# Order of TensorE's work in the attention stage: where the transposes of x and the state's products stand, with two banks for z

## The chip, the cores and the metric

The kernel runs on one core of a Trainium2 chip. The metric is the device time of one execution in microseconds (us); the kernel before was timed in three runs, and one more execution was taken with the profiler on.

## The reference, cut to what matters

The input x is 8 x 512 x 128 in float32. Each row of 128 is normalised to xn. Two branches use xn, and both are added to x.

```python
v = xn @ Wv * (1 - DECAY)                       # DECAY = 0.99
k, q = sigmoid(xn @ Wk + bk), sigmoid(xn @ Wq + bq)
# in blocks of 128 tokens, 4 to a batch:
a = einsum('bntd,bnsd->bnts', q, k) * decays    # inside a block, lower triangle
y = einsum('bnts,bnsv->bntv', a, v)
y2 = (q times the decayed sum of k^T v over the earlier blocks) * decays[:, :1]
attention = (y + y2) @ Wo
ffn = (silu(xn @ wg.T) * (xn @ wu.T)) @ wd.T    # hidden 384, int weights / 127
out = x + attention + ffn
```

## The kernel before, in words

The program is written out by hand for five engines, each with its own list of instructions, joined by semaphores. There is no planner: the order on each engine is the order of the calls in its block. The work goes batch by batch, eight batches (b = 0 to 7) of T = 512 tokens, that is NB = 4 blocks of 128.

**Attention stage.** For batch b TensorE does this: `transpose_xn` (L460) turns the four blocks of xn into ps_t; `keys_queries` (L464 to L467) makes ps_k and then ps_q by three products each in the one-pass float32r type, from a high and a low part of the transposed x; `k_tokens` (L477) turns three blocks of k back into token order; `scores` (L483) makes k times q for each block; `key_values` (L491) makes k^T x of three blocks in ps_kv; `attend` (L499) multiplies xn with the masked scores into ps_z; `add_state` (L507) adds the state's product with the decayed q into the same ps_z. The last four but the transposes are in plain float32, and the trace has two TensorE records for each of their products: `scores` is x8, `key_values` and `add_state` are x6, `attend` is x8. The transposes have one record each (x4, x3).

**Who feeds it.** ScalarE rounds ps_t to xT_hi (L239), makes kT and qT by a sigmoid (L243, L249), scales the turned k (k_tok, L253), copies ps_kv to kv (L259) and rounds ps_z to z_hi (L265). VectorE normalises (L338, L343, L351), makes the low part of x (L356), masks the scores (L360), and makes the low part of z (L365). GpSimd makes rstd (L198, L200), the decayed q (q_state, L206) and the running state (L210, L213). In the first passes ScalarE and VectorE also prepare the FFN weights (L269, L275, L369). `total_low` (L514) sums whether a low part of these weights is needed; VectorE turns it into `exact` (L421), and TensorE loads it into a register (L602) and branches on it ahead of the last batch's attention.

The loop of TensorE before (L589 to L602) is, for b = 0 to 6:

```python
k_tokens(b); scores(b); transpose_xn(b + 1); key_values(b); attend(b)
keys_queries(b + 1); add_state(b)
```

So between the last product of `keys_queries(b + 1)` and `scores(b + 1)`, which waits for qT, there stand `add_state(b)` and `k_tokens(b + 1)`. `attend(b)` waits for z_lo of batch b - 1 (L497), as there is one bank ps_z.

**Hidden layer.** `hidden_layer` (L517 to L578) first finishes batch 7: `k_tokens`, `scores`, `gate_up(0, 0)`, `key_values`, `attend`, `gate_up(0, 1)`, `add_state`. Then for each batch it interleaves the gate and up products (L520, L523), `down` (ps_kv, L520 and L523), `add_attention` (L537 to L539) and `transpose_out` (L548). Each `gate_up` is four float32r products of 512 columns. In ScalarE's list, `silu_gate` (L280), `high_h` (L284) and `copy_oT` (L291) follow; in VectorE's, `hidden` (L375), `low_h` (L380) and `residual` (L387).

Of the kernel before, what the change touches and what calls it, by code (L numbers as in the profile page):

```python
# [7 lines left out]
F32 = mybir.dt.float32  # L8
# [11 lines left out]
def build(nc, x, attn_w, ffn_w, decay, out):  # L20
# [10 lines left out]
    with ExitStack() as ctx:  # L31
# [39 lines left out]
        xT_lo = sb("xT_lo", [P, B, T], F32R)  # L71
        qT = sb("qT", [P, T])
        kT = sb("kT", [P, T])
        q_state = sb("q_state", [P, LB * P])
        k_tok = sb("k_tok", [P, LB, P])
        att = sb("att", [P, NB, P])
        kv = sb("kv", [P, LB, P])
        state = sb("state", [P, LB - 1, P])
        z_hi = sb("z_hi", [P, B, T], F32R)
        z_lo = sb("z_lo", [P, B, T], F32R)  # L80
        silu_g = sb("silu_g", [P, NH, T])
# [5 lines left out]


        ps_t = psum("ps_t")
        ps_s = psum("ps_s")  # L90
        ps_k = psum("ps_k")
        ps_q = psum("ps_q")
        ps_kt = psum("ps_kt")
        ps_a = psum("ps_a")
        ps_kv = psum("ps_kv")
        ps_z = psum("ps_z")
        gate_bank = [ps_t, ps_k, ps_kt]
        up_bank = [ps_s, ps_q, ps_a]
        ps_o, ps_y = ps_kv, ps_z

        x_loaded = [sem(f"x{b}_loaded") for b in range(B)]
        attn_w_loaded = sem("attn_w_loaded")
# [82 lines left out]
        @block.gpsimd  # L185
        def _(pool):
            nc.gpsimd.memset(identity[:], 0.0).then_inc(blank_ready, 1)
            nc.gpsimd.memset(ones[:], 1.0)
            nc.gpsimd.memset(eps[:], EPS)
            nc.gpsimd.memset(minus_half[:], -0.5).then_inc(consts_ready, 1)  # L190
            pool.wait_ge(blank_ready, 1)
            nc.gpsimd.affine_select(out=identity[:], in_=identity[:], compare_op=ALU.not_equal, fill=1.0,
                                    base=0, pattern=[[-1, P]], channel_multiplier=1).then_inc(identity_ready, 1)

            def rsqrt_var(b):
                blocks = slice(b * NB, (b + 1) * NB)
                pool.wait_ge(mean_var_ready, b + 1)
                nc.gpsimd.tensor_tensor(var_eps[:, blocks], mean_var[:, blocks, 1], eps[:], ALU.add).then_inc(var_eps_ready, 1)  # L198
                pool.wait_ge(var_eps_ready, b + 1)
                nc.gpsimd.tensor_tensor(rstd[:, blocks], var_eps[:, blocks], minus_half[:], ALU.pow).then_inc(rstd_ready, 1)  # L200

            def decay_q(b):
                pool.wait_ge(q_ready, b + 1)
                if b > 0:
                    pool.wait_ge(z_psum_ready, b)
                nc.gpsimd.tensor_tensor(q_state[:], qT[:, P:T], q_dec, ALU.mult).then_inc(q_state_ready, 1)  # L206

            def sum_state(b):
                pool.wait_ge(kv_ready, b + 1)
                nc.gpsimd.tensor_tensor(state[:, 0], kv[:, 0], kv[:, 1], ALU.add).then_inc(state_ready, 1)  # L210
                for n in range(1, LB - 1):
                    pool.wait_ge(state_ready, b * (LB - 1) + n)
                    nc.gpsimd.tensor_tensor(state[:, n], state[:, n - 1], kv[:, n + 1], ALU.add).then_inc(state_ready, 1)  # L213

            def low_h(b, c):
                pool.wait_ge(h_hi_ready, b * NH + c + 1)
                nc.gpsimd.tensor_tensor(h_lo[:, c], h[:, c], h_hi[:, c].bitcast(F32),  # L217
                                        ALU.subtract).then_inc(h_lo_ready[c], 1)

            pool.wait_ge(consts_ready, 1)  # L220
            rsqrt_var(0)
            rsqrt_var(1)
            pool.wait_ge(decay_loaded, 16)
            for b in range(B):
                decay_q(b)
                if b + 2 < B:
                    rsqrt_var(b + 2)
                sum_state(b)
            for b in range(B - 1):
                low_h(b, 1)  # L230

        @block.scalar
        def _(act):
# [21 lines left out]

            def copy_kv(b):
                act.wait_ge(kv_psum_ready, b + 1)
                for n in range(LB):
                    last = nc.scalar.activation(kv[:, n], ps_kv[:, n * P:(n + 1) * P], ACT.Copy,  # L259
                                                scale=float(DECAY ** (-P * n)))  # L260
                last.then_inc(kv_ready, 1)

            def high_z(b):
                act.wait_ge(z_psum_ready, b + 1)
                nc.scalar.copy(z_hi[:, b], ps_z[:]).then_inc(z_hi_ready, 1)  # L265

            def high_ffn(m):
                act.wait_ge(ffn_w_loaded[m], 16)
# [31 lines left out]
            act.wait_ge(decay_loaded, 16)  # L300
            sigmoid_k(0)
            sigmoid_q(0)
            for b in range(B):
                if b > 0:
                    high_z(b - 1)
                decay_k_tok(b)
                if b < B - 1:
                    high_xT(b + 1)
                    copy_kv(b)
                    if b < 3:  # L310
                        high_ffn(b)
                    if 1 <= b < 4:
                        sum_low_ffn(b - 1)
                    sigmoid_k(b + 1)
                    sigmoid_q(b + 1)
            silu_gate(0, 0)
            copy_kv(B - 1)
            silu_gate(0, 1)
            high_h(0, 0)
            high_z(B - 1)  # L320
# [13 lines left out]
        def _(dve):  # L334
# [27 lines left out]

            def low_z(b):
                dve.wait_ge(z_hi_ready, b + 1)
                nc.vector.tensor_tensor(z_lo[:, b], ps_z[:], z_hi[:, b].bitcast(F32), ALU.subtract).then_inc(z_lo_ready, 1)  # L365

            def low_ffn(m):
                dve.wait_ge(ffn_hi_ready, m + 1)
# [34 lines left out]
            norm_aggregate(2)  # L403
            dve.wait_ge(decay_loaded, 16)
            for b in range(B):
                if b > 0:
                    low_z(b - 1)
                mask_att(b)
                if b + 3 < B:
                    norm_stats(b + 3)  # L410
                if b + 1 < B:
                    low_xT(b + 1)
                if b + 3 < B:
                    norm_aggregate(b + 3)
                if b + 2 < B:
                    norm_apply(b + 2)
                if b < 3:
                    low_ffn(b)
                if b == 4:
                    dve.wait_ge(lo_total_ready, 1)  # L420
                    nc.vector.tensor_scalar(exact[:], ps_s[0:1, 0:1], 0.0, None, ALU.is_equal).then_inc(exact_ready, 1)  # L421
            hidden(0, 0)
            hidden(0, 1)
            low_h(0, 0)
# [24 lines left out]
        def _(pe):  # L449
            def warm_up(n):  # L450
                for _ in range(n):
                    nc.tensor.matmul(ps_s[:, 0:P], identity[:], identity[:], start=True, stop=True)

            def cols(n):
                return slice(n * P, (n + 1) * P)
# [17 lines left out]

            def k_tokens(b):
                pe.wait_ge(k_ready, b + 1)
                for n in range(LB):
                    last = nc.tensor.transpose(ps_kt[:, cols(n)], kT[:, cols(n)], identity[:])  # L477
                last.then_inc(k_tok_psum_ready, 1)
# [7 lines left out]
            def key_values(b):  # L486
                pe.wait_ge(k_tok_ready, b + 1)
                if b == 0:
                    pe.wait_ge(wvo_lo_ready, 1)
                for n in range(LB):  # L490
                    last = nc.tensor.matmul(ps_kv[:, cols(n)], k_tok[:, n], xn[:, b % XN, n], start=True, stop=True)  # L491
                last.then_inc(kv_psum_ready, 1)

            def attend(b):
                pe.wait_ge(att_ready, b + 1)
                if b > 0:
                    pe.wait_ge(z_lo_ready, b)  # L497
                for n in range(NB):
                    nc.tensor.matmul(ps_z[:, cols(n)], xn[:, b % XN, n], att[:, n], start=(n == 0), stop=False)  # L499

            def add_state(b):
                pe.wait_ge(q_state_ready, b + 1)
                pe.wait_ge(kv_ready, b + 1)
                for n in range(LB):
                    if n >= 1:
                        pe.wait_ge(state_ready, b * (LB - 1) + n)
                    last = nc.tensor.matmul(ps_z[:, cols(n + 1)], kv[:, 0] if n == 0 else state[:, n - 1],  # L507
                                            q_state[:, cols(n)], start=False, stop=(n == LB - 1))
                last.then_inc(z_psum_ready, 1)

            def total_low():
                for m in range(3):
                    pe.wait_ge(lo_sum_ready, m + 1)
                    last = nc.tensor.matmul(ps_s[0:1, 0:1], lo_sum[:, m:m + 1], ones[:], start=(m == 0), stop=(m == 2))  # L514
                last.then_inc(lo_total_ready, 1)

            def hidden_layer(with_lo):  # L517
# [35 lines left out]
                scores(b)  # L553
                gate_up(0, 0)
                key_values(b)
                attend(b)
                gate_up(0, 1)
                add_state(b)
                for b in range(B):
                    gate_up(b, 2)  # L560
                    if b > 0:
# [25 lines left out]
            pe.wait_ge(qk_lo_ready, 1)  # L587
            keys_queries(0)
            for b in range(B - 1):  # L589
                k_tokens(b)  # L590
                scores(b)
                transpose_xn(b + 1)
                key_values(b)
                attend(b)
                keys_queries(b + 1)
                add_state(b)
                if b == 3:
                    pe.wait_ge(consts_ready, 1)
                    total_low()
                if b == B - 3:  # L600
                    pe.wait_ge(exact_ready, 1)
                    fits = pe.value_load(exact[0:1, 0:1], min_val=0, max_val=1)  # L602
# [35 lines left out]
```

## Time and profile before

| | us |
|---|---|
| median of 3 runs (lowest, highest) | 110.84 (110.69, 111.53) |
| the profiled execution's own time | 110.73 |
| its span, first to last instruction | 108.9 |
| PE busy | 96.4 (88% of the span) |
| DVE busy | 67.6 (62%) |
| ACT busy | 65.9 (60%) |
| POOL busy | 35.3 (32%) |

PE is TensorE's matmuls, PEld its weight loads, DVE is VectorE, ACT is ScalarE, POOL is GpSimd. The time of the execution holds 1.8 us beyond the span. The records of matmuls overlap, as each is shown with a modelled end: the distance from one start to the next is what a product costs TensorE. The chain of work that ended last is built from such ends, one piece behind the other, so its pieces can be added.

### The profile page before, as it was taken

To read this page: it belongs to the slowest core of one execution; us is meant where nothing else is said; L and a number is where in the kernel's file an instruction comes from. 1 tells how busy PE (TensorE), PEld (TensorE's weight loads), DVE (VectorE), ACT (ScalarE), POOL (GpSimd) and SP (SyncE) were. 2 spreads that over 40 slices of the span, in tenths; PEclk is the share of its full clock that TensorE was granted. 3 is DMA by queue.
4 is the path that set the end of the run, shared out by engine and by line. 5 is a ranking of instruction groups with operands and counts; after the bars stand their busy time and mean duration, and the time that the engine had idled before them with its cause. 6 is when DMAs were issued, how large, how long until landed. Compare 5 with 4: busy or idle time off the path is not lost.

```text
span 108.9 us, 1639 instructions
## 1 busy us (share of the span) xinstructions
PE 96.4 (88%) x562; PEld 80.9 (74%) x562; DVE 67.6 (62%) x176; ACT 65.9 (60%) x135; POOL 35.3 (32%) x56
## 2 busy tenths in 40 slices
PE   4929999999999999999999979797998979797830
PEld 4918598989898989898986767575766767585410
DVE  0258869888896877570557566756747565755720
ACT  3402557797978667666977565758476565758220
POOL 2040473747475647424234040220404040220000
PEclk9996799999999999999999999999999999999997
DMA  3999700000000000000000003030300203030212
GB/s 56 323 332 298 171 0 3 6 0 0 0 0 9 0 0 0 0 0 6 3 0 0 0 0 96 0 96 0 97 5 20 77 3 96 0 96 0 84 36 78
DMA packets 9193, 5.43 MB, mean 50 GB/s; under 512 B 352, under 2 KB 8928, under 8 KB 9184
## 3 DMA queue, kind: packets, MB, share of 16 engines
q1 hardware_dynamic: 8896, 4.79, 15.7%
q10 hardware_dynamic: 288, 0.53, 1.9%
q8 instruction: 5, 0.08, 0.3%
q14 instruction: 4, 0.03, 0.1%
HBM read 3.21 MB, written 2.10 MB: 49 GB/s over the span
## 4 chain that ended last, share of the span: by engine, by line
PE 74%; ACT 8%; DVE 8%; DMA 4%; issue 2%; POOL 1%; DVEq 0%; POOLq 0%
PE ps_a L483 7%; PE ps_kv L520 7%; PE ps_z L499 7%; PE ps_kv L523 5%; PE ps_kv L491 5%; PE ps_z L507 5%; DVE h_lo L380 4%; ACT oT L291 4%; PE ps_t L460 4%; DMA x_all<-in_x 4%; ACT h_hi L284 3%; PE ps_kt L477 2%; PE ps_k L465 2%; PE ps_k L467 2%; PE ps_k L464 2%; PE ps_q L464 2%
## 5 line engine op out<-in xcount | busy, mean ns | idle before, releaser
L217 POOL TENSOR_TENSOR h_lo<-h,h_hi 128x512 fp32r<-128x512 f32 x7 | 9.1, 1298 | 31.1 <-ACT h_hi L284 31.1
L284 ACT CAST h_hi<-h 128x512 fp32r<-128x512 f32 x24 | 14.8, 617 | 0.4 <-DVE h L375 0.4
L380 DVE TENSOR_TENSOR h_lo<-h,h_hi 128x512 fp32r<-128x512 f32 x17 | 11.6, 686 | 5.2 <-ACT h_hi L284 5.2
L520 PE MATMUL ps_kv<-h_lo,ffn_hi 128*128 128x512 f32 x24 | 10.6, 441 | 4.2 <-DVE h_lo L380 4.2
L206 POOL TENSOR_TENSOR q_state<-qT,decay_t 128x384 f32<-128x384 f32 x8 | 8.0, 1001 | 10.5 <-ACT qT L249 10.5
L351 DVE TENSOR_SCALAR xn<-x_all,mean_var,rstd 128x128 f32<-128x128 f32 x32 | 10.0, 374 | 1.8 <-POOL rstd L200 1.8
L365 DVE TENSOR_TENSOR z_lo<-ps_z,z_hi 128x512 fp32r<-128x512 f32 x8 | 5.5, 690 | 8.8 <-ACT z_hi L265 8.8
L239 ACT CAST xT_hi<-ps_t 128x512 fp32r<-128x512 f32 x8 | 4.7, 586 | 9.3 <-PE ps_t L460 9.3
L520 PEld LDWEIGHTS ps_kv<-h_lo,ffn_hi 128*128 128x128 f32 x24 | 4.5, 187 | 7.8 <-DVE h_lo L380 7.0
L338 DVE BATCH_NORM_STATS2 stats<-x_all 128x6 f32<-128x128 f32 x32 | 6.9, 279 | 4.9 <-DMA x_all<-in_x 4.9
L375 DVE SCALAR_TENSOR_TENSOR h<-ps_q,silu_g 128x512 f32<-128x512 f32 x8 | 5.5, 692 | 6.9 <-ACT silu_g L280 6.9
L280 ACT ACTIVATE silu_g<-ps_k 128x512 f32<-128x512 f32 x8 | 4.8, 598 | 7.8 <-PE ps_k L523 7.8
L523 PE MATMUL ps_kv<-h_hi,ffn_hi 128*128 128x512 f32 x24 | 9.5, 395 | 0.0
L375 DVE SCALAR_TENSOR_TENSOR h<-ps_s,silu_g 128x512 f32<-128x512 f32 x8 | 5.5, 692 | 6.1 <-ACT silu_g L280 6.1
L243 ACT ACTIVATE kT<-ps_k,attn_f 128x512 f32<-128x512 f32 x8 | 5.5, 690 | 6.2 <-PE ps_k L467 6.1
L483 PE MATMUL ps_a<-qT,kT 128*128 128x128 f32 x64 | 8.8, 281 | 0.3 <-ACT qT L249 0.3
L280 ACT ACTIVATE silu_g<-ps_t 128x512 f32<-128x512 f32 x8 | 4.8, 598 | 6.6 <-PE ps_t L523 6.5
L499 PE MATMUL ps_z<-att,xn 128*128 128x128 f32 x64 | 8.5, 275 | 0.0
L200 POOL TENSOR_TENSOR rstd<-var_eps,minus_half 128x4 f32<-128x4 f32 x8 | 8.1, 1017 | 0.6
L483 PEld LDWEIGHTS ps_a<-qT,kT 128*128 128x128 f32 x64 | 7.7, 191 | 0.6 <-ACT qT L249 0.5
L499 PEld LDWEIGHTS ps_z<-att,xn 128*128 128x128 f32 x64 | 7.8, 192 | 0.0
L291 ACT COPY oT<-ps_kv 128x512 f32<-128x512 f32 (+1 forms) x9 | 4.8, 540 | 4.3 <-PE ps_kv L523 4.3
(101 smaller groups left out, 240.9 us busy)
## 6 DMA issues: line engine op xcount, KB each, us to landing
x_all<-in_x SPq DMA_DIRECT2D x8, 256.0 KB, 5.8
out_y<-y_out SPq DMA_DIRECT2D x7, 256.0 KB, 2.3
ffn_int<-in_ffn_w SPq DMA_DIRECT2D x3, 192.0 KB, 5.5
attn_f<-in_attn_w ACTq DMA_DIRECT2D x1, 257.0 KB, 3.4
decay_t<-in_decay ACTq DMA_DIRECT2D x1, 256.5 KB, 4.4
out_y<-y_out SPq DMA_DIRECT2D x2, 128.0 KB, 3.0
```

Of the source, the lines that this page charges most:

```text
L200: nc.gpsimd.tensor_tensor(rstd[:, blocks], var_eps[:, blocks], minus_half[:], ALU.pow).then_inc(rstd_ready, 1)
L217: nc.gpsimd.tensor_tensor(h_lo[:, c], h[:, c], h_hi[:, c].bitcast(F32), ALU.subtract).then_inc(h_lo_ready[c], 1)
L280: nc.scalar.activation(silu_g[:, c], gate_bank[c][:], ACT.Silu, scale=SCALE).then_inc(silu_ready, 1)
L284: nc.scalar.copy(h_hi[:, c], h[:, c]).then_inc(h_hi_ready, 1)
L291: nc.scalar.copy(oT[:, cols], ps_o[:, cols]).then_inc(oT_ready, 1)
L351: nc.vector.tensor_scalar(xn[:, b % XN, n], x_all[:, at, :], mean_var[:, at, 0:1], rstd[:, at:at + 1], ALU.subtract, ALU.mult).then_inc(xn ...
L375: nc.vector.scalar_tensor_tensor(h[:, c], up_bank[c][:], SCALE * SCALE, silu_g[:, c], ALU.mult, ALU.mult).then_inc(h_ready, 1)
L380: nc.vector.tensor_tensor(h_lo[:, c], h[:, c], h_hi[:, c].bitcast(F32), ALU.subtract).then_inc(h_lo_ready[c], 1)
L483: last = nc.tensor.matmul(ps_a[:, cols(n)], kT[:, cols(n)], qT[:, cols(n)], start=True, stop=True)
L499: nc.tensor.matmul(ps_z[:, cols(n)], xn[:, b % XN, n], att[:, n], start=(n == 0), stop=False)
L520: nc.tensor.matmul(bank[:], ffn_hi[:, m, cols(c)], lo, start=start, stop=False)
L523: return nc.tensor.matmul(bank[:], ffn_hi[:, m, cols(c)], hi, start=False, stop=stop)
```

## The change

TensorE's loop becomes, for b = 1 to 6: `transpose_xn(b + 1)`, `k_tokens(b)`, `scores(b)`, `key_values(b)`, `add_state(b - 1)`, `attend(b)`, `keys_queries(b + 1)`. For b = 0 the transposes of x stay behind the scores, and there is no `add_state`. In `hidden_layer`, `add_state(6)` stands between `key_values(7)` and `attend(7)`, and a wait for z_lo of batch 6 stands ahead of the first `gate_up(0, 2)`. q_state, kv and state get two buffers, and z two banks (ps_z0, ps_z1); the bank ps_s goes, and gate and up products are spread over the banks anew. `total_low` moves from the end of pass 3 to pass 4, behind `key_values(4)`, and writes into a free column of ps_kt. On ScalarE `high_z(b - 1)` moves from the head of pass b behind `copy_kv(b)`. On VectorE `low_z(b - 1)` moves from the head of pass b behind `norm_apply(b + 2)`, and `norm_stats(b + 3)` behind it.

```diff
-        gate_bank = [ps_t, ps_k, ps_kt]
-        up_bank = [ps_s, ps_q, ps_a]
-        ps_o, ps_y = ps_kv, ps_z
+        z_bank = [ps_z0, ps_z1]
+        gate_bank = [ps_t, ps_kt, ps_a]
+        up_bank = [ps_k, ps_q, ps_z0]
+        ps_o, ps_y = ps_kv, ps_z1
...
             def decay_q(b):
                 pool.wait_ge(q_ready, b + 1)
-                if b > 0:
-                    pool.wait_ge(z_psum_ready, b)
-                nc.gpsimd.tensor_tensor(q_state[:], qT[:, P:T], q_dec, ALU.mult).then_inc(q_state_ready, 1)
+                if b > 1:
+                    pool.wait_ge(z_psum_ready, b - 1)
+                nc.gpsimd.tensor_tensor(q_state[:, b % 2], qT[:, P:T], q_dec, ALU.mult).then_inc(q_state_ready, 1)
...
             def copy_kv(b):
                 act.wait_ge(kv_psum_ready, b + 1)
+                if b > 1:
+                    act.wait_ge(z_psum_ready, b - 1)
...
-            for b in range(B):
+            for b in range(B - 1):
+                decay_k_tok(b)
+                high_xT(b + 1)
+                copy_kv(b)
                 if b > 0:
                     high_z(b - 1)
-                decay_k_tok(b)
-                if b < B - 1:
-                    high_xT(b + 1)
-                    copy_kv(b)
-                    if b < 3:
-                        high_ffn(b)
-                    if 1 <= b < 4:
-                        sum_low_ffn(b - 1)
-                    sigmoid_k(b + 1)
-                    sigmoid_q(b + 1)
+                if b < 3:
+                    high_ffn(b)
+                if 1 <= b < 4:
+                    sum_low_ffn(b - 1)
+                sigmoid_k(b + 1)
+                sigmoid_q(b + 1)
+            decay_k_tok(B - 1)
             silu_gate(0, 0)
             copy_kv(B - 1)
+            high_z(B - 2)
             silu_gate(0, 1)
...
             for b in range(B):
+                mask_att(b)
+                if b + 1 < B:
+                    low_xT(b + 1)
+                if b == 4:
+                    dve.wait_ge(lo_total_ready, 1)
+                    nc.vector.tensor_scalar(exact[:], ps_kt[0:1, LB * P:LB * P + 1], 0.0, None, ALU.is_equal).then_inc(exact_ready, 1)
+                if b + 2 < B:
+                    norm_apply(b + 2)
                 if b > 0:
                     low_z(b - 1)
-                mask_att(b)
                 if b + 3 < B:
                     norm_stats(b + 3)
-                if b + 1 < B:
-                    low_xT(b + 1)
-                if b + 3 < B:
                     norm_aggregate(b + 3)
-                if b + 2 < B:
-                    norm_apply(b + 2)
...
             def k_tokens(b):
                 pe.wait_ge(k_ready, b + 1)
+                if b == 5:
+                    pe.wait_ge(exact_ready, 1)
...
             def attend(b):
                 pe.wait_ge(att_ready, b + 1)
-                if b > 0:
-                    pe.wait_ge(z_lo_ready, b)
+                if b > 1:
+                    pe.wait_ge(z_lo_ready, b - 1)
...
                 scores(b)
                 gate_up(0, 0)
                 key_values(b)
+                add_state(b - 1)
                 attend(b)
                 gate_up(0, 1)
                 add_state(b)
+                pe.wait_ge(z_lo_ready, b)
...
             for b in range(B - 1):
+                if b > 0:
+                    transpose_xn(b + 1)
                 k_tokens(b)
                 scores(b)
-                transpose_xn(b + 1)
+                if b == 0:
+                    transpose_xn(b + 1)
                 key_values(b)
+                if b == 4:
+                    pe.wait_ge(consts_ready, 1)
+                    total_low()
+                if b > 0:
+                    add_state(b - 1)
                 attend(b)
                 keys_queries(b + 1)
-                add_state(b)
-                if b == 3:
-                    pe.wait_ge(consts_ready, 1)
-                    total_low()
```

## Rows read from the trace of the kernel before

**Rows 1.** The page's slices: granted TensorE clock in 40 equal slices, in tenths.
```profile
PEclk9996799999999999999999999999999999999997
```

**Rows 2.** Chain that ended last, pass 2 (start us, us, what).
```profile
23.53 0.67 PE ps_z L507 x6
24.20 0.33 PE ps_kt L477 x3
24.53 0.94 PE ps_a L483 x8
25.47 0.44 PE ps_t L460 x4
25.90 0.67 PE ps_kv L491 x6
26.57 0.89 PE ps_z L499 x8
...
28.64 0.23 PE ps_q L467
```

**Rows 3.** Timeline, from the projections of batch 2 to its scores (start, duration).
```profile
22.87 0.69 ACT L243 ACTIVATE kT<-ps_k,attn_f 128x512 f32<-128x512 f32 x1
...
23.13 0.40 PE L467 MATMUL ps_q<-xT_lo,qk_hi 128*128 128x512 f32 x1
...
23.57 0.69 ACT L249 ACTIVATE qT<-ps_q,attn_f 128x512 f32<-128x512 f32 x1
...
24.31 0.97 PEld L483 LDWEIGHTS ps_a<-qT,kT 128*128 128x128 f32 x8
...
24.36 1.10 PE L483 MATMUL ps_a<-qT,kT 128*128 128x128 f32 x8
```

**Rows 4.** Chain that ended last, projection and scores of batch 0.
```profile
10.67 0.43 PE ps_k L464
...
12.86 0.70 ACT qT L249
...
13.60 1.16 PE ps_a L483 x8
```

**Rows 5.** Chain that ended last, around the sum of the low parts.
```profile
34.88 0.22 PE ps_s L514 x6
35.10 0.48 PE ps_kt L477 x3
35.58 0.89 PE ps_a L483 x8
```

**Rows 6.** Timeline, ScalarE in passes 1 and 2.
```profile
21.75 0.52 ACT L269 CAST ffn_hi<-ffn_int 128x384 fp32r<-128x384 int32 x1
...
22.58 0.21 ACT L275 ACTIVATION_READ_ACCUMULATOR lo_abs<-ffn_lo 128x1 f32 x1
...
24.23 0.59 ACT L265 CAST z_hi<-ps_z 128x512 fp32r<-128x512 f32 x1
...
24.72 0.59 ACT L253 ACTIVATE k_tok<-ps_kt,decay_t 128x384 f32<-128x384 f32 x1
```

**Rows 7.** Timeline, what leads to xn of batch 2 in pass 0.
```profile
14.93 1.01 POOL L200 TENSOR_TENSOR rstd<-var_eps,minus_half 128x4 f32<-128x4 f32 x1
...
15.23 0.59 ACT L239 CAST xT_hi<-ps_t 128x512 fp32r<-128x512 f32 x1 [1.21 <-PE ps_t L460]
...
16.25 0.67 DVE L356 TENSOR_TENSOR xT_lo<-ps_t,xT_hi 128x512 fp32r<-128x512 f32 x1
...
17.13 1.32 DVE L351 TENSOR_SCALAR xn<-x_all,mean_var,rstd 128x128 f32<-128x128 f32 x4
```

**Rows 8.** Chain that ended last, from batch 7's scores to the first down product.
```profile
52.49 0.23 PE ps_t L520
...
57.51 0.44 PE ps_kv L520
```

**Rows 9.** Timeline, the first down product's weight load and what released it.
```profile
57.45 0.19 PEld L520 LDWEIGHTS ps_kv<-h_lo,ffn_hi 128*128 128x128 f32 x1 [0.38 <-DVE h_lo L380]
```

More of the change, by code:

```diff
@@ L73, in build @@
         kT = sb("kT", [P, T])
-        q_state = sb("q_state", [P, LB * P])
+        q_state = sb("q_state", [P, 2, LB * P])
         k_tok = sb("k_tok", [P, LB, P])
         att = sb("att", [P, NB, P])
-        kv = sb("kv", [P, LB, P])
-        state = sb("state", [P, LB - 1, P])
+        kv = sb("kv", [P, 2, LB, P])
+        state = sb("state", [P, 2, LB - 1, P])
         z_hi = sb("z_hi", [P, B, T], F32R)
@@ L89, in build @@
         ps_t = psum("ps_t")
-        ps_s = psum("ps_s")
+        ps_z0 = psum("ps_z0")
         ps_k = psum("ps_k")
@@ L95, in build @@
         ps_kv = psum("ps_kv")
-        ps_z = psum("ps_z")
-        gate_bank = [ps_t, ps_k, ps_kt]
-        up_bank = [ps_s, ps_q, ps_a]
-        ps_o, ps_y = ps_kv, ps_z
+        ps_z1 = psum("ps_z1")
+        z_bank = [ps_z0, ps_z1]
+        gate_bank = [ps_t, ps_kt, ps_a]
+        up_bank = [ps_k, ps_q, ps_z0]
+        ps_o, ps_y = ps_kv, ps_z1
         x_loaded = [sem(f"x{b}_loaded") for b in range(B)]
@@ L203, in decay_q @@
                 pool.wait_ge(q_ready, b + 1)
-                if b > 0:
-                    pool.wait_ge(z_psum_ready, b)
-                nc.gpsimd.tensor_tensor(q_state[:], qT[:, P:T], q_dec, ALU.mult).then_inc(q_state_ready, 1)
+                if b > 1:
+                    pool.wait_ge(z_psum_ready, b - 1)
+                nc.gpsimd.tensor_tensor(q_state[:, b % 2], qT[:, P:T], q_dec, ALU.mult).then_inc(q_state_ready, 1)
             def sum_state(b):
                 pool.wait_ge(kv_ready, b + 1)
-                nc.gpsimd.tensor_tensor(state[:, 0], kv[:, 0], kv[:, 1], ALU.add).then_inc(state_ready, 1)
+                nc.gpsimd.tensor_tensor(state[:, b % 2, 0], kv[:, b % 2, 0], kv[:, b % 2, 1], ALU.add).then_inc(state_ready, 1)
                 for n in range(1, LB - 1):
                     pool.wait_ge(state_ready, b * (LB - 1) + n)
-                    nc.gpsimd.tensor_tensor(state[:, n], state[:, n - 1], kv[:, n + 1], ALU.add).then_inc(state_ready, 1)
+                    nc.gpsimd.tensor_tensor(state[:, b % 2, n], state[:, b % 2, n - 1], kv[:, b % 2, n + 1],
+                                            ALU.add).then_inc(state_ready, 1)
             def low_h(b, c):
@@ L257, in copy_kv @@
                 act.wait_ge(kv_psum_ready, b + 1)
+                if b > 1:
+                    act.wait_ge(z_psum_ready, b - 1)
                 for n in range(LB):
-                    last = nc.scalar.activation(kv[:, n], ps_kv[:, n * P:(n + 1) * P], ACT.Copy,
+                    last = nc.scalar.activation(kv[:, b % 2, n], ps_kv[:, n * P:(n + 1) * P], ACT.Copy,
                                                 scale=float(DECAY ** (-P * n)))
@@ L264, in high_z @@
                 act.wait_ge(z_psum_ready, b + 1)
-                nc.scalar.copy(z_hi[:, b], ps_z[:]).then_inc(z_hi_ready, 1)
+                nc.scalar.copy(z_hi[:, b], z_bank[b % 2][:]).then_inc(z_hi_ready, 1)
             def high_ffn(m):
@@ L364, in low_z @@
                 dve.wait_ge(z_hi_ready, b + 1)
-                nc.vector.tensor_tensor(z_lo[:, b], ps_z[:], z_hi[:, b].bitcast(F32), ALU.subtract).then_inc(z_lo_ready, 1)
+                nc.vector.tensor_tensor(z_lo[:, b], z_bank[b % 2][:], z_hi[:, b].bitcast(F32), ALU.subtract).then_inc(z_lo_ready, 1)
             def low_ffn(m):
@@ L405, in _ @@
             for b in range(B):
+                mask_att(b)
[6 more added lines that the diff above has]
+                    norm_apply(b + 2)
                 if b > 0:
                     low_z(b - 1)
-                mask_att(b)
                 if b + 3 < B:
                     norm_stats(b + 3)
-                if b + 1 < B:
-                    low_xT(b + 1)
-                if b + 3 < B:
                     norm_aggregate(b + 3)
-                if b + 2 < B:
-                    norm_apply(b + 2)
                 if b < 3:
                     low_ffn(b)
-                if b == 4:
-                    dve.wait_ge(lo_total_ready, 1)
-                    nc.vector.tensor_scalar(exact[:], ps_s[0:1, 0:1], 0.0, None, ALU.is_equal).then_inc(exact_ready, 1)
             hidden(0, 0)
@@ L451, in warm_up @@
                 for _ in range(n):
-                    nc.tensor.matmul(ps_s[:, 0:P], identity[:], identity[:], start=True, stop=True)
+                    nc.tensor.matmul(ps_z1[:, 0:P], identity[:], identity[:], start=True, stop=True)
             def cols(n):
@@ L489, in key_values @@
                     pe.wait_ge(wvo_lo_ready, 1)
+                else:
+                    pe.wait_ge(kv_ready, b)
                 for n in range(LB):
@@ L495, in attend @@
                 pe.wait_ge(att_ready, b + 1)
-                if b > 0:
-                    pe.wait_ge(z_lo_ready, b)
+                if b > 1:
+                    pe.wait_ge(z_lo_ready, b - 1)
                 for n in range(NB):
-                    nc.tensor.matmul(ps_z[:, cols(n)], xn[:, b % XN, n], att[:, n], start=(n == 0), stop=False)
+                    nc.tensor.matmul(z_bank[b % 2][:, cols(n)], xn[:, b % XN, n], att[:, n], start=(n == 0), stop=False)
             def add_state(b):
@@ L506, in add_state @@
                         pe.wait_ge(state_ready, b * (LB - 1) + n)
-                    last = nc.tensor.matmul(ps_z[:, cols(n + 1)], kv[:, 0] if n == 0 else state[:, n - 1],
-                                            q_state[:, cols(n)], start=False, stop=(n == LB - 1))
+                    last = nc.tensor.matmul(z_bank[b % 2][:, cols(n + 1)], kv[:, b % 2, 0] if n == 0 else state[:, b % 2, n - 1],
+                                            q_state[:, b % 2, cols(n)], start=False, stop=(n == LB - 1))
                 last.then_inc(z_psum_ready, 1)
@@ L513, in total_low @@
                     pe.wait_ge(lo_sum_ready, m + 1)
-                    last = nc.tensor.matmul(ps_s[0:1, 0:1], lo_sum[:, m:m + 1], ones[:], start=(m == 0), stop=(m == 2))
+                    last = nc.tensor.matmul(ps_kt[0:1, LB * P:LB * P + 1], lo_sum[:, m:m + 1], ones[:], start=(m == 0), stop=(m == 2))
                 last.then_inc(lo_total_ready, 1)
```

## The prediction

> **What bounds the kernel now.** I read the page's shares first, then the chain that ended last in order of time, then the timeline of two passes with all engines. The shares say that TensorE is busy for 88% of the span, and the slices say that its granted clock is at nine tenths or more but in the fourth and fifth slice, 8.2 to 13.6 us, and in the last [rows 1]. The chain says more: through the whole attention stage it runs from one TensorE piece to the next with no other engine in it. One pass of it is 0.67 (state's products), 0.33 (k turned), 0.94 (scores), 0.44 (x turned), 0.67 (key-values), 0.89 (attend), and six projections from 27.46 to 28.87, 1.41 [rows 2]. The sum is 5.35 us. The first pass has no state's products behind it yet, and one pass has `total_low` in it; the others repeat this pattern.
>
> Two things in these pieces matter for a change of order. First, the pieces show no price for a change of kind. A record of a plain float32 product costs 0.67 / 6 = 0.112 in the key-values, which follow transposes, and again 0.67 / 6 in the state's products, which follow float32r projections; inside the long run of `attend` it is 0.89 / 8 = 0.111; a transpose is 0.33 / 3 = 0.44 / 4 = 0.11 wherever it stands [rows 2]. Second, one piece is too long: the scores take 0.94, where eight records at 0.111 are 0.89. The timeline says why. The last q projection starts at 23.13 and is over at 23.53; ScalarE's sigmoid of q runs 23.57 to 24.26; the first weight load of the scores starts at 24.31 [rows 3]. So the scores start 0.05 after qT is there: they are already waiting for ScalarE, and the chain hides it only because `k_tokens` ends at nearly the same moment. In pass 0, where nothing but three transposes stands in between, the chain does go through ScalarE: qT 12.86 to 13.56, scores over at 14.76 [rows 4]. That is 1.20 from the end of the sigmoid to the end of the scores. In pass 2 it is 25.47 - 24.26 = 1.21 [rows 2, 3]. The same latency holds with and without work in front. The one pass where the scores take 0.89 is the one with 0.22 of extra work ahead of them (`total_low`) [rows 5].
>
> So the path from the end of the q projection (P) to the end of the scores is fixed at 0.04 + 0.70 + 1.21 = 1.94 or so, whatever TensorE does meanwhile, as long as that is short enough. What TensorE does in that gap is free. Today it holds `add_state` and `k_tokens`, 0.67 + 0.33 = 1.00, and the gap ahead of the scores' own 0.89 is 1.94 - 0.89 = 1.05. It is filled all but 0.05.
>
> **The change part by part.** *The loop, b = 1 to 6.* The same 35 records and six projections are issued in each pass. What changes is what stands in the gap: `transpose_xn` (0.44) and `k_tokens` (0.33), 0.77 instead of 1.00. `add_state` (0.67) moves out of it to behind `key_values`, where TensorE is the bound, and the transposes of x (0.44) move in from there. A pass becomes 1.94 (P to the end of the scores) + 0.67 + 0.67 + 0.89 + 1.41 = 5.58 in place of 1.94 + 0.44 + 0.67 + 0.89 + 1.41 = 5.35. That is +0.23 for each of six passes: +1.38. TensorE will stand still some 0.28 ahead of the scores.
>
> *The last batch.* From P of batch 7 to the end of its scores the 1.94 holds again. In the hidden layer's head the list then has an `add_state(6)` more than before, +0.67, and nothing came out of it: before, that product lay in the gap behind `keys_queries(7)`, which now holds `k_tokens(7)` alone. +0.67 on the path. The register load and the branch stand in the same gap; before, `add_state(6)` ran over them, now they have the idle part of the gap, 1.05 - 0.33 = 0.72, and I cost them at 0 (bounds 0 to +0.3, for a branch that takes longer than that).
>
> *total_low.* Now 0.22, and the k transposes behind it 0.48 in place of 0.33, less the 0.05 that the scores then do not lose: 0.32 [rows 5]. Behind `key_values(4)` it lies on TensorE's bound part: 0.22 to 0.37, as the 0.15 may or may not follow it there, and no 0.05 comes back. I take 0.37, as the nearest row shows the 0.15: +0.05.
>
> *Second bank, second buffers, weaker waits.* They take away waits of `attend` on z_lo and of GpSimd on ps_z. No piece of the chain ends such a wait, so I cost it at 0. The order of grouping, as said, is worth 0.00 by the rows; its bound is 0.01 for each change of kind, three fewer in a pass (six before, three after), 21 in all: 0 to -0.2. I take 0.
>
> *ScalarE.* `high_z(b - 1)` now starts when `add_state(b - 1)` is done. In times of pass 2: scores over at 25.47, key-values 26.14, state 26.81, so the cast starts at 26.85. It holds the engine 0.49 (24.23 to 24.72), and in passes 1 and 2 the FFN cast, the sum and its read follow, 21.75 to 22.79, 1.04 [rows 6]: free at 28.38. The sigmoid of k can start 0.04 after its projections end, 26.81 + 0.89 + 0.71 + 0.04 = 28.45. It is in time by 0.07; if it were late, q would be late by as much. Bounds 0 to +0.3 in each of two passes; I take 0. Queued behind `high_z` are these and the sigmoids, and TensorE's transposes of k wait for them.
>
> *VectorE and GpSimd.* The transposes of x now need xn at P, earlier than before. The tightest is pass 0. rstd is ready at 15.94; xT_hi at 15.82; `low_xT` takes 0.67 from 15.85, and then `norm_apply(2)` 1.32, over at 17.85 [rows 7]. TensorE asks for the blocks from P on, which is one pass ahead of 23.53, at 18.18 [rows 2]. Even if it is late, the transposes have the 0.28 of the gap as slack. In later passes the order gives over 1 us. `low_z(b - 1)` slips to the end of the pass, but the second bank lets it: only `attend(b + 1)` waits for it. Cost 0.
>
> *Hidden layer's head.* The first `down` waited already for VectorE's h_lo (0.44 in place of 0.23, from 57.51) [rows 8, 9]. Afterwards VectorE and ScalarE have low_z(6) and high_z(6) to do there. With copy_kv(7) behind key-values, z(6) follows 0.67 later, low_z(6) is over some 0.7 after that, and `hidden(0, 0)` 0.6 later, while silu(0, 1) waits for `gate_up(0, 1)`, which moved by the same 0.67. So high_h, low_h and with them `down` slip with TensorE, and the stall of 0.21 stays: batch 7's scores, over at 52.49 before, are over at 53.9, and the first `down` goes from 57.51 to 59.6 [rows 8]. Bounds: -0.2 (the stall goes) to +0.6 (one VectorE operation more in front); I take 0. From there the chain is paced by oT, h_hi, h_lo and `down` as before.
>
> Sum: 1.38 + 0.67 + 0.05 = +2.1. On the profiled execution 110.73 + 2.1 = 112.8; the median of the runs lies 0.1 above that execution, so 112.9.
>
> The clock is a place where a rule speaks against the change. In the rows TensorE stays at the upper level from pass 1 to the end of the stage, with three and four transposes apart from each other in each pass [rows 1, 2]. The Trainium skill, TensorE: Matmul & The Clock Gate, Part 4 (PE-mode transpose), says that transposes do not keep the clock up as other matmuls do. By that rule seven transposes in a row with a stall behind them are a worse pattern than three and four apart. Nothing in the sum above hangs on it.
>
> **The rivals.** (1) *Changes of kind cost time after all* (the other side). Place: TensorE's array at each switch between transpose, float32 and float32r. 21 switches fewer; from 2.1 / 21 = 0.10 each, the change is not slower, and at 0.15 each it gives 110.8 + 2.1 - 3.2 = 109.8. For it: the modelled ends of matmuls might smear such a cost over the pieces, and the scores' 0.05 stands behind a switch. Against: starts and ends add up to the same 0.111 everywhere, the key-values stand behind the same switch without it, and it vanishes in the pass where qT is early. Half way, at 0.05 each, it would be 111.9. (2) *ScalarE becomes the bound* in the passes with FFN work, or the hidden layer's head loses a VectorE operation: +0.3 to +1.0, 113.2 to 113.9. For it is the margin of 0.07. (3) *The clock falls* in the stalls behind seven transposes. A projection took 0.43 at the lower level of 1.2 GHz against 0.23 at 2.4 [rows 2, 4], so one pass at the lower level would cost the part bound by TensorE, 3.64 x 0.2 / 0.23 = +3.1: 116.0, more if it recurs. The skill's rule on transposes, named above, would make this one likelier. Against it: in pass 0 a stall before the scores did not lower the clock [rows 1, 4]. (4) *The scores do not wait for qT* as I read it: then the order would be worth nothing either way and only total_low's 0.05 is left: 110.9.
>
> **How the numbers follow.** My forecast 0.74; rival 2 0.10; rival 3 0.02; rival 1 0.08, of which half at 0.1 or more for each switch; rival 4 0.06. A measurement tells about 1% here, that is 1.1 us: slower means over 111.95. Slower: 0.74 + 0.10 + 0.02 and a part of rival 1, 0.87. Same: rival 4 and a part of 1, 0.09. Faster: 0.04. The likeliest case alone spans 112.3 to 113.4, from -0.2 and the unknown of total_low and the switches to the two ScalarE delays. The range reaches down to rival 1's half way and up to rival 2: 111.7 to 113.8.
>
> **What would show it.** Right: the chain enters ScalarE's qT in each pass from b = 1 on; TensorE is idle about 0.28 ahead of L483's counterpart; a pass takes 5.58; the scores end 1.21 after the sigmoid of q; the key-values, state and attend pieces stay 0.67, 0.67, 0.89; the first `down` of the hidden layer comes 2.1 later, and the rest is as long as before. Wrong: passes of 5.35 or less, pieces shorter than 0.111 a record, no idle time before the scores, or a slice of the clock below nine tenths in the middle of the stage.

## The result, and the profile after

The changed kernel takes 113.12 us in the median of 4 runs (113.05 to 113.22), against 110.85 of 4 runs of the kernel before on the same chip: a ratio of 1.0194, 95% interval 1.0151 to 1.0237. The change makes the kernel slower; whether by 2%, the interval leaves open. The forecast was 112.9, within 111.7 to 113.8.

The page's slices of the granted clock, to be held against [rows 1]:

```profile
PEclk9995899999999999999999999999999999999999
```

The fourth and fifth slices are low in both kernels (0.6 and 0.7 before, 0.5 and 0.8 now), and from the sixth on the clock is at nine tenths or more, through the rest of the attention stage and behind it.

The chain that ended last, pass 2 and the start of pass 3 (start us, us, what); it answers to [rows 2]:

```profile
23.66 0.44 PE ps_t L464 x4
24.09 0.33 PE ps_kt L483 x3
...
24.43 1.16 PE ps_a L489 x8
25.59 0.67 PE ps_kv L499 x6
26.26 0.67 PE ps_z L515 x6
26.93 0.89 PE ps_z L507 x8
...
29.23 0.44 PE ps_t L464 x4
```

A pass is 29.23 - 23.66 = 5.57 where it was 5.35. The pieces for the state's products, the key-values and attend kept their 0.67, 0.67 and 0.89; only the scores are longer, 1.16 in place of 0.94. The timeline shows what they wait for; it answers to [rows 3]:

```profile
23.70 0.69 ACT L251 ACTIVATE qT<-ps_q,attn_f 128x512 f32<-128x512 f32 x1
...
24.43 0.97 PEld L489 LDWEIGHTS ps_a<-qT,kT 128*128 128x128 f32 x8 [0.25 <-ACT qT L251]
```

The weight loads stood idle for 0.25 ahead of this one and were released by the sigmoid of q (qT). From the end of that sigmoid, 24.39, to the end of the scores, 25.59, it is 1.20, the latency that the kernel before has too [rows 2, 3, 4].

The chain in pass 4 and at the first down product; it answers to [rows 5, 8]:

```profile
37.40 0.22 PE ps_kt L522 x6
37.62 0.87 PE ps_z L515 x6
...
59.59 0.45 PE ps_kv L528
```

`total_low` takes 0.22, and the state's products behind it take 0.87 in place of 0.67. The first down product starts 59.59 - 57.51 = 2.08 later than before. The span grew by 111.2 - 108.9 = 2.3; the 0.2 between lies behind the last compute. From the end of the chain's last y_out to the end of the span it is 4.0 where it was 3.8, and in the traces of the ten kernels below it is 3.5 to 4.2, so 0.2 is within what this stretch varies by.

### The profile page after: what moved, and what is told of

Its sections match the earlier page's. It is cut to its first block, busy times and chain, and to the rows that moved or that the text cites. A ratio compares the mean times of both kernels' runs of the same rounds, so it can differ in the third digit from the quotient of the medians.

```text
span 111.2 us, 1651 instructions
## 1 busy us (share of the span) xinstructions
PE 98.2 (88%) x562; PEld 80.6 (72%) x562; DVE 70.7 (64%) x176; ACT 66.1 (59%) x135; POOL 35.7 (32%) x56
## 4 chain that ended last, share of the span: by engine, by line
PE 72%; ACT 9%; DVE 7%; DMA 4%; issue 2%; POOL 1%; DVEq 0%; ACTq 0%; POOLq 0%
PE ps_a L489 8%; PE ps_kv L528 7%; PE ps_z L507 6%; PE ps_z L515 5%; PE ps_kv L531 5%; PE ps_kv L499 5%; DVE h_lo L385 4%; ACT oT L295 4%; PE ps_t L464 4%; DMA x_all<-in_x 4%; ACT h_hi L288 3%; PE ps_k L469 2%; PE ps_k L468 2%; PE ps_k L471 2%; PE ps_kt L483 2%
## 5 line engine op out<-in xcount | busy, mean ns | idle before, releaser
L356 DVE TENSOR_SCALAR xn<-x_all,mean_var,rstd 128x128 f32<-128x128 f32 x32 | 11.2, 410 | 2.0 <-POOL rstd L201 1.8
L365 DVE TENSOR_TENSOR att<-ps_a,decay_t 128x512 f32<-128x512 f32 x8 | 5.5, 686 | 8.2 <-PE ps_a L489 8.2
L489 PE MATMUL ps_a<-qT,kT 128*128 128x128 f32 x64 | 9.3, 288 | 0.4
L284 ACT ACTIVATE silu_g<-ps_kt 128x512 f32<-128x512 f32 x8 | 4.8, 598 | 7.8 <-PE ps_kt L531 7.8
L380 DVE SCALAR_TENSOR_TENSOR h<-ps_k,silu_g 128x512 f32<-128x512 f32 x8 | 5.5, 690 | 5.1 <-ACT silu_g L284 5.1
L263 ACT ACTIVATE kv<-ps_kv 128x128 f32<-128x128 f32 x24 | 4.9, 278 | 5.2 <-PE ps_kv L499 5.1
```

The costliest lines, as they stand in the source:

```text
L284: nc.scalar.activation(silu_g[:, c], gate_bank[c][:], ACT.Silu, scale=SCALE).then_inc(silu_ready, 1)
L356: nc.vector.tensor_scalar(xn[:, b % XN, n], x_all[:, at, :], mean_var[:, at, 0:1], rstd[:, at:at + 1], ALU.subtract, ALU.mult).then_inc(xn ...
L380: nc.vector.scalar_tensor_tensor(h[:, c], up_bank[c][:], SCALE * SCALE, silu_g[:, c], ALU.mult, ALU.mult).then_inc(h_ready, 1)
L489: last = nc.tensor.matmul(ps_a[:, cols(n)], kT[:, cols(n)], qT[:, cols(n)], start=True, stop=True)
```

## The experiments

Each kernel is compared with the kernel before in runs on the same chip. The median of the kernel before was 110.38 beside kernels 1 to 4, 110.61 beside 5, 6, 7 and 10, and 110.65 beside 8 and 9, so a difference of some tenths is read from the traces alone. The changed kernel itself did not run beside them: its 113.12 belongs to 110.85.

**1. The state's products back in the gap.** The changed kernel with this edit (and `add_state(b - 1)` gone from the hidden layer's head):

```diff
-                if b > 0:
-                    transpose_xn(b + 1)
                 k_tokens(b)
...
-                if b > 0:
-                    add_state(b - 1)
                 attend(b)
                 keys_queries(b + 1)
+                add_state(b)
+                if b + 2 < B:
+                    transpose_xn(b + 2)
```

> The changed kernel, but the state's products of batch b stand again right behind the projections of batch b + 1, with the transposes of x and of k behind them. Theory (the gap between the q projection and the scores, 1.05 us, costs nothing to fill; what is moved out of it is paid in full): the gap now holds 0.67 + 0.44 + 0.33 = 1.44, more than 1.05, so TensorE never stands still and a pass is its own work, 5.30 in place of 5.57 (changed) and 5.35 (before). Less 0.27 for six passes and less 0.67 at batch 7: 2.3 us under the changed kernel, 110.8, equal to the kernel before within 0.4. Rival (grouping the float32 products matters): this order has one change of kind more in a pass than the changed kernel, so it would be at or above 113.1. Rival (second bank or the new order on VectorE and ScalarE costs the time): those are kept here, so it would stay at 113.1.

Measured: 112.41 (before: 110.38), ratio 1.0181 (1.0115 to 1.0247). My theory missed by 1.6, and by more against the kernel before: this one is 2.0 over it, where I expected them equal. The chain of this kernel, one pass:

```profile
25.00 0.91 PE ps_a L489 x8
25.91 0.02 issue
25.93 0.70 DVE att L365
...
26.68 1.16 PE ps_z L507 x8
```

The wait for qT is gone, as foreseen, but a pass takes 5.67, as the chain now leaves TensorE for VectorE. There is a second gap: from the end of the scores, 25.91, to the end of attend, 27.84, it is 1.93, as the chain goes through VectorE's mask (att), so 1.93 - 0.89 = 1.04 of other work is free there. Here only the key-values (0.67) stand in it. In the kernel before, the transposes of x stand there too, 0.44 + 0.67 = 1.11 [rows 2]. That is the theory from here on: with G1 the work between the q projection and the scores and G2 the work between the scores and attend, a pass is 3.19 (scores 0.89, attend 0.89, projections 1.41) + the larger of 1.05 and G1 + the larger of 1.04 and G2.

Batch 7 did not give its 0.67 back either. From the end of its scores to the first down product it is 5.50 here (53.91 to 59.41), against 5.71 in the changed kernel (53.88 to 59.59) and 5.02 before. The chain leaves TensorE there for kv, z_hi, h, h_hi and h_lo.

**2. The transposes of x behind the scores.** Only the state's products stay moved:

```diff
-                if b > 0:
-                    transpose_xn(b + 1)
                 k_tokens(b)
                 scores(b)
-                if b == 0:
-                    transpose_xn(b + 1)
+                transpose_xn(b + 1)
```

> The changed kernel, but the transposes of x stand behind the scores again in every pass; only the state's products stay moved. Theory: the gap holds k_tokens alone, 0.33 of 1.05; a pass is 1.94 + 0.44 + 0.67 + 0.67 + 0.89 + 1.41 = 6.02, 0.44 more than the changed kernel's, six times: +2.6, 115.8. TensorE stands idle some 0.7 ahead of the scores. Rival (it is the place of the transposes of x that cost the changed kernel its time): at or under 113.1.

Measured: 115.22, ratio 1.0426 (1.0363 to 1.0488). Its chain:

```profile
30.50 0.70 ACT qT L251
...
31.24 1.16 PE ps_a L489 x8
...
36.51 0.70 ACT qT L251
```

A pass is 6.01 (30.50 to 36.51), and the chain goes through the sigmoid of q itself. The time is 0.6 under what I expected, with the kernel before 0.47 faster in these runs too; the pass is as foreseen. So the state's products alone lose 0.66 a pass (5.35 to 6.01), and the transposes of x, moved up on top of that, win 0.44 (6.01 to 5.57). Neither is a price of its own: kernel 1 has the transposes of x moved up without the state's products, and it loses 0.32 (5.35 to 5.67).

**3 and 4. Needless work in the first gap.** Ahead of the transposes of k, whose results are unchanged:

```diff
+                for _ in range(2):   # 5 in the other kernel
+                    nc.tensor.transpose(ps_kt[:, cols(LB)], identity[:], identity[:])
```

> The changed kernel with two needless transposes of the identity ahead of each batch's transposes of k (their result is read by nobody). Theory: 0.22 of work in a gap with 0.28 left costs nothing in passes 1 to 6 and 7, and 0 to 0.05 in pass 0: 113.1, the piece of the chain in front of the scores gone. Rival (TensorE's sum of work sets the time): +0.22 eight times, 114.9.

> As the one with two, with five needless transposes, 0.55. Theory: the gap then holds 0.77 + 0.55 = 1.32 against 1.05, +0.27 in six passes, and up to 0.35 and 0.16 in batches 0 and 7: +1.6 to +2.1 over the changed kernel, 114.7 to 115.2. Rival (sum of work): +0.55 eight times, 117.5. Together with the one with two it fixes where the free part ends: between 0.22 and 0.55 of extra work.

Measured: 113.11 with two, 114.75 (114.41 to 115.65) with five. One pass of each, two first:

```profile
29.80 0.22 PE ps_kt L483 x2
...
30.35 0.95 PE ps_a L491 x8
```

```profile
31.49 0.55 PE ps_kt L483 x5
...
32.36 0.89 PE ps_a L491 x8
33.26 0.72 PE ps_kv L501 x6
```

The 0.22 came out of the scores' wait, 1.16 to 0.95, and the time stayed; a pass is 5.57 as in the changed kernel. With 0.55 the wait is gone, 0.89, and the rest is paid: 1.6 over the kernel with two, and 5.88 a pass. The key-values' 0.72 is 0.05 longer than their records. The timeline points to a third wait, for k_tok: it is over at 32.98, and their weight loads start at 33.04. It has less time when the scores follow the turned k at once.

**5. Needless work in the second gap.** Kernel 1 with three such transposes between `key_values` and `attend`, in passes 1, 2, 3, 5 and 6:

> The kernel with the state's products back in the gap (112.4), with three needless transposes of the identity between key_values and attend in passes 1, 2, 3, 5 and 6. New theory: there is a second gap, from the end of the scores to the start of attend, some 1.04 us, set by VectorE's masking; key_values alone, 0.67, leaves 0.37 of it empty. 0.33 of extra work there costs nothing: 112.4, and the piece in which the chain goes through VectorE is gone or nearly gone. Rival (that kernel is slow because of its changes of kind or its sum of work): +0.33 five times, 114.1.

Measured: 112.53 (112.32 to 113.63), with the chain back on TensorE:

```profile
31.86 0.71 PE ps_kv L499 x6
32.58 0.33 PE ps_kt L609 x3
32.91 0.90 PE ps_z L507 x8
```

0.33 of work more, attend 0.90 in place of 1.16 behind VectorE, a pass of 5.68: the second gap is real, and free to fill.

**6. More changes of kind.** Kernel 1 with the transposes of x one by one between the state's products:

> The kernel with the state's products back in the gap (112.4), with the transposes of x put one by one between the state's products: four changes between float32 product and transpose more in each of six passes, 24 in all, with the same work, at a place where TensorE is never idle. Theory (a change of kind costs nothing, at most 0.01): 112.4 to 112.6. Rival (a change of kind costs 0.05 to 0.15): 113.6 to 116.

Measured: 113.05 (112.44 to 113.67); the median is over what I expected, and the runs spread over 1.2. In the profiled execution most of that lies ahead of the edit: the scores of batch 0 start at 14.02 where kernel 1 has 13.25, and the granted clock from 11.5 to 12.5 is 0.50 where kernel 1 has 1.00. The place of the edit settles the rest:

```profile
29.93 0.22 PE ps_z L526 x2
30.15 0.11 PE ps_t L531
30.26 0.22 PE ps_z L526 x2
30.48 0.11 PE ps_t L531
30.59 0.22 PE ps_z L526 x2
...
31.03 0.33 PE ps_kt L483 x3
```

The same ten records take 31.03 - 29.93 = 1.10, where they took 0.67 + 0.44 = 1.11 in two runs. A change between float32 product and transpose costs nothing that the trace shows, and a pass is 5.67 as in kernel 1. Changes to and from float32r are not tested by this, but the changed kernel has as many of them in a pass as the kernel before.

**7. The sigmoid of q in halves**, on the changed kernel:

```diff
-                nc.scalar.activation(qT[:], ps_q[:], ACT.Sigmoid, bias=bq_c).then_inc(q_ready, 1)
+                for i in range(2):
+                    part = slice(i * T // 2, (i + 1) * T // 2)
+                    nc.scalar.activation(qT[:, part], ps_q[:, part], ACT.Sigmoid, bias=bq_c).then_inc(q_ready, 1)
```

with `scores` waiting for each half ahead of its two blocks.

> The changed kernel with the sigmoid of q in two halves of 256 columns, so that the first two blocks of the scores wait for the first half alone. Theory: the gap ahead of the scores shrinks by what a half saves, about 0.28, to about 0.77, just what the transposes of x and k fill; TensorE's idle time goes, a pass takes 5.30 to 5.35 in place of 5.57, and batches 0 and 7 win as much: 2.0 to 2.2 under the changed kernel, 110.9 to 111.1. Rival (the scores wait for something else, or ScalarE's longer list becomes the bound): no gain or a loss, 113.1 or more.

Measured: 111.46 (111.30 to 111.75; before: 110.61). That is 1.66 less than the changed kernel, or 1.4 less when each is held against the kernel before beside it, and 0.4 or more short of the theory. Its chain (scores and attend, pass 1, then pass 2):

```profile
18.74 0.96 PE ps_a L492 x8
...
21.04 0.89 PE ps_z L510 x8
...
24.10 0.96 PE ps_a L492 x8
...
26.40 1.12 PE ps_z L510 x8
```

The scores take 0.96, and pass 1 takes 5.36. But attend takes 1.12 in passes 2 and 3. Its timeline there:

```profile
29.87 1.00 POOL L207 TENSOR_TENSOR q_state<-qT,decay_t 128x384 f32<-128x384 f32 x1 [2.05 <-ACT qT L253]
30.13 1.16 DVE L376 TENSOR_TENSOR ffn_lo<-ffn_int,ffn_hi 128x384 fp32r<-128x384 int32 x1
...
31.21 0.68 DVE L367 TENSOR_TENSOR att<-ps_a,decay_t 128x512 f32<-128x512 f32 x1
```

VectorE's `low_ffn` takes 1.16 beside GpSimd's q_state, and the mask starts late behind it. These two passes take 5.58, not 5.36.

**8. low_ffn earlier.** Kernel 7 with VectorE's `low_ffn(b)` ahead of `norm_stats(b + 3)`:

> The kernel with the sigmoid of q in halves (111.5), with VectorE's low_ffn ahead of norm_stats in passes 0 to 2. In that kernel passes 2 and 3 took 5.58, as attend waited 0.23 for the mask, and the mask for low_ffn, which took 1.16 beside GpSimd's q_state. Theory: low_ffn takes 0.55 where GpSimd is idle, as in the kernel before, and the mask is on time: passes 2 and 3 at 5.36 to 5.40, 0.3 to 0.45 less in all, 111.0 to 111.2. Rival (VectorE is slower for another reason, its own order or PSUM): low_ffn stays over 1 us at its new place, 111.5.

Measured: 111.19 (before: 110.65). The end of one pass and the mask of the next:

```profile
28.34 0.54 DVE L376 TENSOR_TENSOR ffn_lo<-ffn_int,ffn_hi 128x384 fp32r<-128x384 int32 x1
...
30.17 0.69 DVE L367 TENSOR_TENSOR att<-ps_a,decay_t 128x512 f32<-128x512 f32 x1
```

The same instruction takes 0.54 away from GpSimd's, the mask follows at once, and the pass is 5.36 (scores to scores, 23.81 to 29.17). The same holds for all three of its instructions, 0.54 to 0.55. The median fell by 0.3.

**9. The halves on the kernel before.**

> The kernel before with the sigmoid of q in halves alone. Theory: its gap ahead of the scores holds 1.00 and is then longer than needed, so only the last 0.05 of a pass goes: passes of 5.30, and pass 0 wins 0.25 and batch 7 0.05: 0.6 under the kernel before. Against 1.65 that the same edit won on the changed kernel. Rival (the halves help by themselves, whatever stands in the gap): 1.6 under.

Measured: 110.36 against 110.65, ratio 0.9982 (0.9949 to 1.0015): no difference that can be measured, and surely not 1.6. The 0.6 that I expected is just outside the interval too, though the trace has what it was added up from: the scores take 0.89 and a pass 5.30. The gap was already full.

**10. A version that beats both.** The kernel before with the halves, and in the hidden layer's list of ScalarE:

```diff
-                copy_oT(b)
                 if b < B - 1:
                     high_h(b + 1, 0)
+                copy_oT(b)
```

> The kernel before with the sigmoid of q in halves, and with high_h(b + 1, 0) ahead of copy_oT(b) on ScalarE in the hidden layer. Theory: in the attention stage both gaps are filled, passes of 5.30, and batches 0 and 7 win 0.25 and 0.05: -0.6. In the hidden layer the chain runs from ps_kv through oT, h_hi and h_lo to the next down, with 0.56 of idle time on TensorE in each of seven batches; with the cast first, h_lo no longer waits for oT: -0.4 to -0.5 each, -3 to -3.5. Together 3.6 to 4.1 under the kernel before. Rival (oT then comes late for transpose_out by as much): only the 0.6 is won.

Measured: 104.77 (104.52 to 105.87; before: 110.61), ratio 0.9515 (0.9443 to 0.9588), more than I expected. The chain, one batch of the hidden layer from `transpose_out` to the next:

```profile
61.79 0.47 PE ps_z L551 x4
...
67.17 0.48 PE ps_z L551 x4
```

5.38 a batch, all on TensorE. In the changed kernel a batch is 6.16, as the chain leaves TensorE for oT, h_hi and h_lo:

```profile
63.89 0.59 ACT oT L295
64.47 0.53 ACT h_hi L288
...
65.03 0.70 DVE h_lo L385
...
65.77 0.50 PE ps_kv L528
...
70.05 0.59 ACT oT L295
```

A batch is 6.16 in the kernel before as well (61.80 to 67.96, oT to oT). 0.78 less, seven times, is 5.5 of the 5.8 won. I had read 0.56 of idle time ahead of `down`, from the modelled end of the transposes of the output. From start to start TensorE lost 0.68 there (these transposes start at 62.54 and take 0.47, `down` starts at 63.69), and 0.10 more in this first down product, 0.33 to the next start where the others have 0.23. Since kernel 9 holds the halves alone, nearly all of it is the swap.

## Why the prediction was right or wrong, point by point

| kernel | G1 | G2 | pass by the rule | pass measured |
|---|---|---|---|---|
| before | 1.00 | 1.11 | 5.35 | 5.35 |
| changed | 0.77 | 1.34 | 5.58 | 5.57 |
| 1, state back in the gap | 1.44 | 0.67 | 5.67 | 5.67 |
| 2, x behind the scores | 0.33 | 1.78 | 6.02 | 6.01 |
| 3, two more | 0.99 | 1.34 | 5.58 | 5.57 |
| 4, five more | 1.32 | 1.34 | 5.85 | 5.88 |
| 5, filled second gap | 1.44 | 1.00 | 5.67 | 5.68 |

The fourth column follows the rule of experiment 1: 3.19 + the larger of 1.05 and G1 + the larger of 1.04 and G2. The 1.05 was read from the kernel before and the 1.04 from kernel 1, so their rows test nothing; the others do. Row 4 leaves out the third wait.

*The loop, +0.23 a pass, +1.38.* Right: 5.57 in the trace, with the idle time before the scores where it was put, and shown to be free time of some 0.28 by the two kernels with needless work and by the halves. Rival 4 falls with it.

*The last batch, +0.67.* Right in the trace: from the end of batch 7's scores to the first down product it is 5.71 where it was 5.02. The reason is incomplete. Kernel 1 has TensorE's old list there and still needs 5.50, with the chain on ScalarE and VectorE: without the extra `add_state` most of the 0.67 would have stayed.

*The start, not in the sum.* The scores of batch 0 are over 0.09 earlier (14.67 against 14.76), as the clock rose earlier: from 11.95 to 12.40 it was granted 0.98 where it was 0.72 before. This is luck, and no part of the change: -0.09 here, +1.48 to the end of batch 7's scores and +0.69 behind them make the 2.08, so it hides what `total_low` cost beyond the forecast.

*total_low, +0.05.* Too small. I took 0.37 for it in its new place; pass 4 takes 6.00 in the trace, 0.43 more than its neighbours. So the term is 0.43 - 0.31 = +0.12, where 0.31 is what it cost before beside 5.35 (39.88 - 34.22 = 5.66).

*Grouping at nothing.* Right: kernel 6 adds 24 changes of kind, and the records stay at 0.11. Rival 1 falls. By the two lists the switches fewer are 18 in the six passes and one at batch 7, not 21; nothing in the sum hangs on it.

*ScalarE, margin 0.07.* Right: in pass 2 of the changed kernel the last FFN piece is over at 28.49, and the sigmoid of k starts at 28.57. Rival 2 did not come about. *VectorE, cost 0.* The number was right, the reason incomplete: `low_ffn` doubled in the changed kernel too (0.55 to 1.15 and more), and the idle time before the scores hid it. Kernel 7 shows what it costs once that cover is gone, 0.23 in each of two passes.

*What bounds the stage.* Here a step failed, though it did not touch the sum: I wrote that the part behind `key_values` is bound by TensorE. That holds only as long as 1.04 of work stands between scores and attend. In the changed kernel 1.34 does, so it was luck that the sentence held; the expectation for kernel 1, built on it, missed by 1.6 us or more.

*The clock.* It did not fall, with seven transposes in a row and a stall behind them in each pass: the granted clock from 13.5 to 52 is 1.00, and rival 3 falls. It is 1.00 in kernel 4 too, over twelve transposes in a row (31.05 to 32.36). By the rule of the Trainium skill (TensorE: Matmul & The Clock Gate, Part 4) the new order was the worse one; in a pass with 28 other float32 records and six projections, this trace shows no loss. The cost that I gave rival 3 was added up wrongly: 3.64 x 0.2 / 0.23 is 3.2, not 3.1.

What is left of the distance from 112.9 to 113.12 is mostly the 0.2 behind the last compute, which the sum did not have and which varies by more from kernel to kernel. Not settled: why the records behind `total_low` are longer, and what holds up the head of the hidden layer in kernel 1.

## What to carry to other kernels

Before moving work on the busiest engine, find the gaps in its list: the places where the next instruction needs an answer from another engine. Each has a length, and work in it is free up to that length; what matters is how the work is shared among the gaps, not which kinds stand side by side. Here two gaps of 1.05 and 1.04 us had 2.11 of work. The order before filled the first all but 0.05 and the second by 0.07 more than it holds, so that what was moved out of one had to be paid in the other. A chain that shows one engine only doesn't show these gaps. For the first, a piece that is 0.05 longer than its records was the hint; the second showed only when kernel 1 took work out of it.

## What the runs showed of the hardware

The same VectorE instruction, with two inputs in SBUF, took 0.55 in the kernel before and 1.15 to 1.28 in the changed one. The view of its line, before and then after:

```profile
L369 DVE TENSOR_TENSOR ffn_lo<-ffn_int,ffn_hi x3: 547/547/549, 18.4 to 28.9; 128x384 fp32r<-128x384 int32 x3
```

```profile
L374 DVE TENSOR_TENSOR ffn_lo<-ffn_int,ffn_hi x3: 1147/1151/1279, 19.0 to 30.3; 128x384 fp32r<-128x384 int32 x3
```

In the changed kernel it started, all three times, while GpSimd multiplied q_state; in the kernel before it did not. The Trainium skill, SBUF — State Buffer, Who interferes with whom, says that a VectorE instruction with two inputs in SBUF contends with a GpSimd instruction that reads SBUF. The trace agrees: kernel 8, which moved it to where GpSimd is idle, has it at 0.54. GpSimd's own multiplication stayed at 1.00 in the changed kernel, where it had started first each time. In one pass of kernel 7 the VectorE instruction started first, by 0.03, and there it is GpSimd's that is longer:

```profile
18.90 0.53 DVE L376 TENSOR_TENSOR ffn_lo<-ffn_int,ffn_hi 128x384 fp32r<-128x384 int32 x1
...
18.93 1.36 POOL L207 TENSOR_TENSOR q_state<-qT,decay_t 128x384 f32<-128x384 f32 x1 [1.48 <-ACT qT L253]
```
